# Routed tiles: norm of the rows one step later and another order of weight casts; phase 1: rows two graphs ahead

### What is the reference?

```python
x = x + _L0_gnn_ref(_layernorm(x), adj, nodemask, Wqk, Wv)        # phase 1 (softmax over all nodes of a graph)
x = x + _L0_ffn_ref(_layernorm(x), W_gate, b_gate, W_thr, b_thr, W_exp, b_exp)   # 8 dense experts, gated
x = x + _L1_gnn_ref(_layernorm(x), adj, W1, b1, W2, b2, W3, b3)   # three graph layers
x = x + _L1_ffn_ref(_layernorm(x), expert_weights, expert_indices, w1, w2)

# the last block, on the first 2048 tokens' worth of routing: gather, grouped MLP, weighted add
xg = x_flat[token_ids]                          # sorted by expert
for e in range(8):
    h = gelu(xg @ w1[e])                        # 256 -> 1024
    y = where(bin_ids == e, h @ w2[e], y)       # 1024 -> 256
out = zeros.at[token_ids].add(w * y)
```

### What does the change do?

In phase 1 the rows of graphs 2 to 4 are loaded at once, and later the rows of graph n + 2 ahead of the adjacency block of graph n (four row buffers as before). The loads of the gate and graph weights move from SyncE's queue to ScalarE's; two small loads are issued after graph 11. In the routed tiles VectorE computes the statistics of tile g + 2 at the end of step g and applies the norm a step later, between the two halves of the low part of the second weight. ScalarE casts the first half of the next first weight before the rows and before the last of the four GELU parts, and VectorE and GpSimd follow that order.

```diff
--- before.py
+++ after.py
@@ -403,29 +403,17 @@
             sp.dma_start(ri_i[:, :].rearrange("p (c k) -> p c k", k=TOP),
                          moe_indices.rearrange("(c p) k -> p c k", p=P)).then_inc(sem("route_in"), 16)
             load1(Graph(1, 0, 1))
-            load1_x(Graph(2, 1, 0))
-            sp.wait_ge(sem("consts_set"), 1)
-            gr = gate_raw[:, :].rearrange("p (k n) -> p k n", k=KD)
-            sp.dma_start(gr[:, :, 0:E], W_gate.rearrange("(k p) n -> p k n", p=P)).then_inc(sem("gate_in"), 16)
-            sp.dma_start(gr[:, :, E:E + 1], W_thr.rearrange("(k p) n -> p k n", p=P),
-                         allow_slow_non_contiguous=True).then_inc(sem("gate_in"), 16)
-            sp.dma_start(gate_bias[:, 0:E], b_gate.partition_broadcast(P)).then_inc(sem("gate_in"), 16)
-            sp.dma_start(gate_bias[:, E:E + 1], b_thr.partition_broadcast(P)).then_inc(sem("gate_in"), 16)
-            load1_x(Graph(3, 1, 1))
-            for l, w in enumerate((W1, W2, W3)):
-                sp.dma_start(gnn_raw[:, l * KD * D:(l + 1) * KD * D].rearrange("p (k n) -> p k n", k=KD),
-                             w.rearrange("(k p) n -> p k n", p=P)).then_inc(sem("gnn_in"), 16)
-            sp.dma_start(rw[:, :].rearrange("p (c k) -> p c k", k=TOP),
-                         moe_weights.rearrange("(c p) k -> p c k", p=P)).then_inc(sem("route_w_in"), 16)
-            load1_adj(Graph(2, 1, 0))
+            for n in range(2, 5):
+                load1_x(Graph(n, n // 2, n % 2))
             for q in range(3):
                 sp.dma_start(bexp_raw[q * QUAD:q * QUAD + E, :], b_exp).then_inc(sem("bias_in"), 16)
+            load1_adj(Graph(2, 1, 0))
+            load1_x(Graph(5, 2, 1))
             for l, b in enumerate((b1, b2)):
                 for q in range(2):
                     sp.dma_start(brow_raw[q * QUAD:q * QUAD + 1, l * D:(l + 1) * D],
                                  b.partition_broadcast(1)).then_inc(sem("bias_in"), 16)
             load1_adj(Graph(3, 1, 1))
-            sp.dma_start(b3_all[:, :], b3.partition_broadcast(P)).then_inc(sem("b3_in"), 16)
 
             def load_expert(e):
                 wv = wraw[:, :].rearrange("p (k e n) -> p k e n", k=KD, e=E)
@@ -439,7 +427,9 @@
                     sem(f"stashed{g.slot}"), 16)
 
             def load_and_stash(g):
-                load1(g)
+                if not isinstance(g.n, int) or g.n + 2 < B:
+                    load1_x(g.plus(2))
+                load1_adj(g)
                 stash(g.plus(-4))
 
             def load_and_zero(g):
@@ -453,12 +443,18 @@
             sp.wait_ge(sem("consts_set"), 3)
             for n in range(4, ZERO_FROM):
                 load_and_stash(Graph(n, n // 2, n % 2))
+                if n == ZERO_FROM - 1:
+                    sp.dma_start(rw[:, :].rearrange("p (c k) -> p c k", k=TOP),
+                                 moe_weights.rearrange("(c p) k -> p c k", p=P)).then_inc(sem("route_w_in"), 16)
+                    sp.dma_start(b3_all[:, :], b3.partition_broadcast(P)).then_inc(sem("b3_in"), 16)
                 if n < 4 + E // 2:
                     load_expert(2 * n - 8)
                     load_expert(2 * n - 7)
             zeroed_by = ZERO_FROM + 2 * ZEROED
             fours_of_graphs(sp, load_and_zero, ZERO_FROM, zeroed_by)
-            fours_of_graphs(sp, load_and_stash, zeroed_by, B)
+            fours_of_graphs(sp, load_and_stash, zeroed_by, B - 4)
+            for n in range(B - 4, B):
+                load_and_stash(Graph(n, n // 2, n % 2))
             for n in range(B - 4, B):
                 stash(Graph(n, n // 2, n % 2))
             for i in range(4):
@@ -732,19 +728,20 @@
                 for h in range(halves(j)):
                     norm_rstd(pool, LNM[h], f"m{h}", uses(j, h))
 
-            def split_h(g):
+            def split_h(g, parts=range(KF // 2)):
                 wait_from(pool, sem("layer2_done"), g.n - 1)
                 width = 2 * halves(g.n) * P
-                for q in range(KF // 2):
+                for q in parts:
                     pool.wait_ge(sem("gelu"), g.n * (KF // 2) + (q + 1))
                     s = slice(q * width, (q + 1) * width)
                     nc.gpsimd.tensor_tensor(h_lo[g.par][:, s], hf[q][:, 0:width],
                                             h_hi[g.par][:, s].bitcast(F32), ALU.subtract).then_inc(sem("h_split"), 1)
 
             def tile_step(g):
-                split_h(g)
+                split_h(g, range(3))
                 if has_next(g, 2):
                     rstd_rows(g.n + 2)
+                split_h(g, [3])
 
 
             pool.wait_ge(sem("b3_in"), 16)
@@ -790,6 +787,15 @@
                 return nc.scalar.copy(dst, src).then_inc(sem(name), 1)
 
 
+            act.wait_ge(sem("consts_set"), 1)
+            act.dma_start(graw[:, :, 0:E], W_gate.rearrange("(k p) n -> p k n", p=P)).then_inc(sem("gate_in"), 16)
+            act.dma_start(graw[:, :, E:E + 1], W_thr.rearrange("(k p) n -> p k n", p=P),
+                          allow_slow_non_contiguous=True).then_inc(sem("gate_in"), 16)
+            act.dma_start(gate_bias[:, 0:E], b_gate.partition_broadcast(P)).then_inc(sem("gate_in"), 16)
+            act.dma_start(gate_bias[:, E:E + 1], b_thr.partition_broadcast(P)).then_inc(sem("gate_in"), 16)
+            for l, w in enumerate((W1, W2, W3)):
+                act.dma_start(gnn_raw[:, l * KD * D:(l + 1) * KD * D].rearrange("p (k n) -> p k n", k=KD),
+                              w.rearrange("(k p) n -> p k n", p=P)).then_inc(sem("gnn_in"), 16)
             for c in range(2):
                 act.wait_ge(sem("qk_turned"), c + 1)
                 copy_const(qkT[:, c * 512:(c + 1) * 512], bank[3 + c][:, :], "qkT_kept")
@@ -951,11 +957,16 @@
                 width = halves(j) * D
                 nc.scalar.copy(mT_hi[:, 0:width], bank[0][:, 0:width]).then_inc(sem("m_hi"), 1)
 
-            def high_w1(j):
-                for c in range(2):
+            def high_w1(j, parts=range(2)):
+                for c in parts:
                     act.wait_ge(sem(f"w1_in{c}"), (j + 1) * 16)
                     f = slice(c * F // 2, (c + 1) * F // 2)
                     nc.scalar.copy(m1h[:, :, f], w1raw[:, :, f]).then_inc(sem("w1_hi"), 1)
+
+            def high_w1_first(j):
+
+                act.wait_ge(sem("layer1_done"), 4 * j)
+                high_w1(j, [0])
 
             def split_w2(j, last=False):
 
@@ -969,11 +980,11 @@
                     nc.scalar.copy(msplit[:, at:at + HW // 2],
                                    wraw[:, HW + q * HW // 2:HW + (q + 1) * HW // 2]).then_inc(sem("w2_hi"), 1)
 
-            def gelu(g):
+            def gelu(g, parts=range(KF // 2)):
                 j = g.n
                 wait_from(act, sem("layer2_done"), j - 1)
                 width = 2 * halves(j) * P
-                for q in range(KF // 2):
+                for q in parts:
                     act.wait_ge(sem("layer1_done"), j * 4 + (q + 1))
                     wait_from(act, sem("h_split"), (j - 1) * 4 + (q + 1))
                     nc.scalar.activation(h_hi[g.par][:, q * width:(q + 1) * width], bank[2 + q][:, 0:width], ACT.Gelu)
@@ -989,9 +1000,14 @@
                 if not (isinstance(g.n, int) and g.n == 1):
                     keep_y(g.plus(-2))
                 split_w2(g.n - 1)
-                gelu(g)
                 if has_next(g, 1):
-                    prepare(g.n + 1)
+                    gelu(g, range(3))
+                    high_w1_first(g.n + 1)
+                    high_rows(g.n + 1)
+                    high_w1(g.n + 1, [1])
+                    gelu(g, [3])
+                else:
+                    gelu(g)
 
 
             act.wait_ge(sem("p_ready"), 1)
@@ -1453,8 +1469,9 @@
                     norm_apply(dve, mx[:, h * D:(h + 1) * D], mxn[:, h * D:(h + 1) * D], LNM[h], f"m{h}", uses(j, h))
 
             def prepare(j):
+                low_w1(j, [0])
                 low_rows(j)
-                low_w1(j)
+                low_w1(j, [1])
 
             def low_rows(j):
                 dve.wait_ge(sem("m_hi"), j + 1)
@@ -1469,8 +1486,8 @@
                     nc.vector.tensor_tensor(m1l[:, :, f], w1raw[:, :, f], m1h[:, :, f].bitcast(F32),
                                             ALU.subtract).then_inc(sem("w1_split"), 1)
 
-            def low_w2(j, last_tile=False):
-                for q in range(2):
+            def low_w2(j, last_tile=False, parts=range(2)):
+                for q in parts:
                     dve.wait_ge(sem("w2_hi"), j * 2 + (q + 1))
                     lo = W2_AT[last_tile] + HW + q * HW // 2
                     nc.vector.tensor_tensor(msplit[:, lo:lo + HW // 2],
@@ -1479,11 +1496,14 @@
                         sem("w2_split"), 1)
 
             def tile_step(g):
-                low_w2(g.n - 1)
+                low_w2(g.n - 1, parts=[0])
+                if has_next(g, 1):
+                    rows_apply(g.n + 1)
+                low_w2(g.n - 1, parts=[1])
```

(7 more changed lines are left out.)

### What does the profiler show before the change?

One profiled execution on the slowest core, in us unless ns is written; L12 is line 12 of the kernel. 1 busy time (PEld: TensorE's weight loads), 2 busy tenths in 40 slices (PEclk: granted clock), 3 DMA queues, 4 the chain that ended last, 5 costly groups with the idle time before them and its releaser, 6 DMA issues.

```text
span 1147.0 us, 27321 instructions
## 1 busy us (share of the span) xinstructions
PE 1084.2 (95%) x6941; PEld 954.3 (83%) x6941; DVE 872.1 (76%) x2580; ACT 558.8 (49%) x1571; POOL 589.7 (51%) x951
## 2 busy tenths in 40 slices
PE   6799995999999998999999999999999999999997
PEld 5566774788888888999999998888888888888886
DVE  4787774888888876766777755888888888888884
ACT  4566563334434447776667773343333433333432
POOL 2454331366666655564556552455555555555442
PEclk9999997999999999999999999999999999999999
DMA  6556665122122225666766661122222222212100
GB/s 173 175 191 214 220 194 166 31 72 76 60 71 75 80 79 170 215 214 219 230 214 212 211 207 48 49 74 69 66 73 62 80 70 66 73 62 80 57 21 21
DMA packets 134531, 135.98 MB, mean 119 GB/s; under 512 B 16492, under 2 KB 120392, under 8 KB 134472
## 3 DMA queue, kind: packets, MB, share of 16 engines
q1 hardware_dynamic: 131400, 126.90, 35.1%
q0 software_dynamic: 3072, 8.39, 2.1%
HBM read 97.10 MB, written 38.14 MB: 118 GB/s over the span
## 4 chain that ended last, share of the span: by engine, by line
PE 81%; DVE 8%; issue 3%; ACT 2%; POOL 2%; DMA 1%; SPq 1%; POOLq 0%; DVEq 0%; ACTq 0%
PE bank L89 21%; PE bank L91 21%; PE bank L90 21%; PE bank L1671 8%; DVE msplit L1476 2%; PE bank L1686 2%; PE bank L1586 1%; DVE msplit L1469 1%; PE bank L1616 1%; PE bank L1567 1%; PE bank L1627 1%; POOL rstd L366 1%; DMA xa<-in_x_dram 1%; DVE mxn L373 1%; DVE xn L373 1%
## 5 line engine op out<-in xcount | busy, mean ns | idle before, releaser
L89 PE MATMUL bank<-wsplit,xT_lo 128*128 128x512 f32 x512 | 209.3, 409 | 0.9 <-ACT my L986 0.9
L90 PE MATMUL bank<-wsplit,xT_hi 128*128 128x512 f32 x512 | 203.5, 398 | 0.0
L91 PE MATMUL bank<-wsplit,xT_hi 128*128 128x512 f32 x512 | 203.4, 397 | 0.0
L1369 DVE SCALAR_TENSOR_TENSOR even<-bank,gw,even 128x256 f32<-128x256 f32 x320 | 153.2, 479 | 27.8 <-PE bank L91 24.0
L658 POOL TENSOR_TENSOR aT_lo<-aT,aT_hi 128x256 fp32r<-128x256 f32 x126 | 94.1, 747 | 138.4 <-ACT aT L898 137.3
L741 POOL TENSOR_TENSOR h_lo<-hf,h_hi 128x512 fp32r<-128x512 f32 (+1 forms) x92 | 120.4, 1330 | 41.2 <-ACT hf L980 39.9
L893 ACT CAST aT_hi<-bank 128x256 fp32r<-128x256 f32 x190 | 71.2, 375 | 129.3 <-PE bank L1671 127.1
L89 PE MATMUL bank<-mT,msplit 128*128 128x256 f32 (+1 forms) x368 | 104.8, 285 | 12.5 <-issue 10.4
L363 POOL TENSOR_SCALAR veps<-mv 128x1 f32<-128x1 f32 x128 | 28.9, 226 | 170.4 <-DVE mv L357 170.4
L91 PEld LDWEIGHTS bank<-wsplit,xT_hi 128*128 128x128 f32 x512 | 96.8, 189 | 23.3
L89 PE MATMUL bank<-gnn_hi,aT_lo 128*128 128x256 f32 x384 | 108.3, 282 | 0.9 <-DVE aT_lo L1310 0.9
(11 more groups left out here) (217 smaller groups left out, 3161.3 us busy)
## 6 DMA issues: line engine op xcount, KB each, us to landing
wraw<-in_L_ffn_w_dram SPq DMA_DIRECT2D x92, 512.0 KB, 4.6
kept<-st SPq DMA_DIRECT2D x64, 192.0 KB, 1.9
xa<-in_x_dram SPq DMA_DIRECT2D x64, 128.0 KB, 2.1
vin<-kept SPq DMA_DIRECT2D x64, 128.0 KB, 2.0
xin<-in_x_dram SPq DMA_DIRECT2D x64, 128.0 KB, 2.2
out_dram<-xo SPq DMA_DIRECT2D x64, 128.0 KB
routed_x<-zeros SPq DMA_DIRECT2D x22, 256.0 KB, 2.2
adjin<-in_adj_dram SPq DMA_DIRECT2D x64, 64.0 KB, 1.8
```

Of the source, the lines that this page charges most:

```text
L89: pe.matmul(out, lhs_lo, rhs_hi, start=first, stop=False)
L90: pe.matmul(out, lhs_hi, rhs_lo, start=False, stop=False)
L91: return pe.matmul(out, lhs_hi, rhs_hi, start=False, stop=last)
L1369: nc.vector.scalar_tensor_tensor(out=dst[:, :], in0=bank[EXPERT_BANK[c]][:, h * D:(h + 1) * D], scalar=gw[g.par][:, e:e + 1], in1=start[:, ...
```

### How long did it take before?

| what | value |
|---|---|
| median of three runs | 1144.16 us (1140.74 to 1149.28) |
| the profiled execution, its own time | 1148.76 us |
| its span in the trace | 1147.0 us |
| TensorE busy, share of the span | 1084.2 us, 95% |
| VectorE busy | 872.1 us, 76% |
| ScalarE busy | 558.8 us, 49% |
| GpSimd busy | 589.7 us, 51% |
| TensorE busy from 0 to 50 us | 37.72 us |
| TensorE busy from 50 to 100 us | 43.63 us |
| TensorE busy from 100 to 150 us | 49.60 us |
| TensorE busy from 550 to 600 us (routed tiles) | 47.58 us |

### What did the forecast say?

The prediction took TensorE to bound the kernel in both places, with gaps where it waits. It summed 1144 - 6 + 1 - 5 to about 1132 to 1134 us, took 1134, and gave a range of 1123 to 1144 us.

### What happened to the run time?

New time over old: 0.9845, so faster.

The changed kernel takes 1128.55 us (median of 4 runs, 1125.21 to 1130.99), against 1144.07 us before (median of 4, 1140.74 to 1149.28). By the medians that is 15.5 us or 1.4% less. The ratio estimated from the single runs is 0.9845, with a 95% interval of 0.9816 to 0.9874; the ratio of the two medians, 0.9864, lies inside it.

The account below looks back on a forecast made before the run.

Parts of the forecast that it names:

- Phase 1, 6 us gained by earlier rows and 1 us lost at the start: Phase 1: rows issued two graphs earlier land before the statistics, gaining 6 us; seven more issues on ScalarE's queue cost 1 us.
- The waits of layer 1 as those after a narrow tile, about 0.7 us each to be had: Routed tiles: layer 1's 10.4 us of waits in 8 places read as steps after narrow tiles; about 0.7 us off each.
- The order of casts gives 5 us by itself: Routed tiles: starting the next first weight's cast right at the end of layer 1 saves 5 us over 7 steps.
- Layer 2's waits stay, as the norm's new place delays as much as it helps: Routed tiles: layer 2's 6.6 us of waits stay; the norm between the halves delays the second weight's next load too.
- The rival, a norm that waits behind GELU's low parts for up to 1 us in each step: Routed tiles: norm waits for GpSimd, 1 us at 22 steps; phase 1 gains half; 1158 us. Slower by over 1%: 0.07.
- the 1132 named beside it: Whole kernel: lower end of the forecast sum, about 1132 to 1134 us; 1134 was taken.
- The outcome held likeliest, within 1% (0.49): Whole kernel: time within 1% of before, chance 0.49; faster by over 1% got 0.44, slower by over 1% 0.07.

### Why was the prediction right in direction and range, and where its steps failed?

The forecast was 1134 us with a range of 1123 to 1144 us, and the kernel takes 1128.55 us instead of 1144.07. The main cause is in the routed tiles, in the step after a narrow tile (the long step: from the copy of a narrow tile's result to the next copy, 13.35 or 14.5 us before, 12.0 to 12.2 us after). TensorE was held up there by two lots of VectorE's work, one after the other: the low part of the next first weight, 1.0 us ahead of layer 1, and that of the second weight, 0.2 us or 0.6 and 0.5 us inside layer 2. The change takes both out of its way. With both parts of that change and phase 1 as before, the kernel takes 1134.15 us, 10.0 us less (ratio 0.9910, 0.9884 to 0.9937). The loads of phase 1 alone bring 6.8 us (1137.30 us; 0.9934, 0.9910 to 0.9958).

- **Phase 1, 6 us gained by earlier rows and 1 us lost at the start: right mechanism, both terms mis-sized.** The net is 6.8 us instead of 5. VectorE's 7.6 us of waiting for rows is all gone, though its wait for ScalarE's cast of the rows grew from 7.0 to 9.4 us. The adjacency of graph 63 is copied at 178.0 to 179.7 us in the five traces with phase 1 as before and at 171.4 to 173.5 us in the three with it changed, 6.6 us earlier in the mean. Part of that came in small pieces: between graphs 30 and 55 the changed kernel gets another 3.0 us ahead (from 1.8 to 4.8 us). VectorE before waits five times for rows there, 1.6 us in all; where the other 1.4 us come from isn't shown. The start lost 4.3 us at graph 3 and not 1 us. With the weights on ScalarE's queue the rows of graph 0 landed later, though issued at the same time as before: their statistics started at 8.02 instead of 5.76 us, and the issue of graph 1's rows on SyncE's queue took 4.96 us instead of 1.69. Putting the seven loads back on SyncE's queue won little of it back (graph 3 at 22.38 us, 23.05 with the other queue and 19.76 before), since the adjacency of graph 2 was then issued behind the weights. That kernel took 1137.55 us against 1137.30 us, so the choice of queue made no difference to the time.
- **The waits of layer 1 as those after a narrow tile, about 0.7 us each to be had: right.** The profile named no releaser. Seven of the eight stand in that step (the other, of 3.46 us, is that of the second tile and stays), and an earlier cast of the first weight took them from 1.00 to 0.29 us each.
- **The order of casts gives 5 us by itself: failed.** Alone it gave 1.0 us (1143.13 us; ratio 0.9992, 0.9970 to 1.0013), no gain clear of the noise. TensorE started layer 1 earlier and then waited inside layer 2 for the second weight, 0.3 and 0.5 us. A wait at the first of two gates is only worth what the second lets through.
- **Layer 2's waits stay, as the norm's new place delays as much as it helps: failed, and it is the step that cost the most.** It put 6.6 us of waits at nothing. Within the long step VectorE did statistics, waited 1.18 us for GpSimd's root, applied the norm and only then turned to the second weight. With the norm a step later the second weight's first half follows the statistics at once (467.01 us, after statistics from 466.36 us on), and the waits in layer 2 are down to 0.5 us in all. Alone this gave nothing either (1143.85 us; 1.0002, 0.9987 to 1.0017), since the wait ahead of layer 1 grew from 1.0 to 1.64 us. The sum took the two parts as one that helps and one that doesn't; the runs show two that help only together, 10.0 us against 0.3 and 1.0.
- **The rival, a norm that waits behind GELU's low parts for up to 1 us in each step: did not come.** VectorE's wait for the root in the routed tiles fell from 23.3 to 6.9 us. TensorE never waited ahead of the turn of the rows in the changed kernel's trace, and once, for 0.2 us, with the tiles alone changed.
- **The range held with some luck.** The terms add up to 10 us (1134; the 1132 named beside it has no term), and the parts measured 6.8 and 10.0 us. In the tiles twice the forecast 5 us came, and not from the order of casts alone, to which those 5 us were put down. A range 21 us wide took that in. The outcome held likeliest, within 1% (0.49), did not come: it was 1.4% by the medians.
- **Two single traces overstated the tiles' gain.** They differ by 14.5 us there. The kernel before has long steps of 14.5 and of 13.35 us; its first trace happened to hold six of 14.5 us, a second one two of six. The size is that of the medians, 10.0 us; the mean of four traces with the old tiles gives 11.

Which of the two lengths a step takes goes with a near tie of two engines. The norm's application, on VectorE, takes 0.41 us in a long step of 13.35 us and 1.53 to 1.55 us in one of 14.5 us. In 24 long steps of four traces GpSimd's subtraction starts 101 to 112 ns behind it in all 12 of 13.35 us and 93 to 99 ns behind it in all 12 of 14.5 us. In those of 14.5 us the application ends 0.15 us after GpSimd's first subtraction does. In five of the six long steps with only the routed tiles changed, and in all six of the whole change, GpSimd starts 145 to 146 ns ahead instead, and the application takes 1.30 us. That fits a resource which only one of the two engines has at a time, and which the earlier one holds to the end of its instruction. The Trainium skill, "SBUF — State Buffer", section "Who interferes with whom", says that VectorE and GpSimd share a pair of ports under an exclusive lock, and that the order of issue decides who is blocked. The traces agree that one engine is held for the whole of the other's instruction. They add that VectorE is recorded as the first to start in all 24, and yet was the one held in the 12 where it led by 99 ns or less. So the cause of the two lengths is read from traces alone: no run moved the two starts on purpose, and what sets them a few nanoseconds apart from step to step isn't shown.

### What carries over to other kernels?

When the step that loses time has two waits on the same late engine, price them together and expect nothing from either alone; ask of each wait what the consumer will run into next. A wait on a small result of another engine (here 1.18 us for a reciprocal root) also holds back all the work queued behind it: put independent work into that gap, even if the result is then used a step later. And before a gain is read off two profiles, profile the kernel before twice, or count the lengths of like steps within one trace.

### What did the hardware show that was not expected?

- One instruction of the kernel before, the norm's application to 128 x 256 values, takes either 0.41 or 1.55 us at the same place of a step, and TensorE's waits in layer 2 change by 0.9 us with it (0.20 and 1.10 us). The step changes by 1.15 us. Starts of GpSimd's subtraction a few nanoseconds apart, 93 to 99 or 101 to 112 ns behind, go with the one or the other.
- GpSimd's subtractions of GELU's output became slower as the kernel became faster: 1558 ns each after, 1330 before, in the same number. They overlap VectorE's instructions for 111 us, against 70 us before. None of it reached TensorE, whose list of waits from 440 to 672 us is empty.
- An issue of a transfer on SyncE's queue, begun at 4.01 us, took 4.96 us where ScalarE had issued seven transfers between 0.96 and 4.8 us (5.36 us with phase 1 alone changed), against 1.69 us before, and 1.85 us with those seven moved back behind it.
